# A recommender tower: low parts of the weights subtracted from a PSUM copy, another order of work in its first unit, and an earlier load of w1

## The edit

A low part was x - hi with both operands in SBUF. Now TensorE first copies the high part into PSUM, by a matmul with the identity (`show`, pieces of at most 512 columns, alternating over the two gram banks, the last two pieces of w1 in the layer banks), and VectorE subtracts that copy. Unit 0 has a list of items of its own, in which two look-ups come before the first turn and all ten before the last. w1's place in the arena no longer overlaps the table spots, so its load follows the tables directly, its memset stands at VectorE's start, and w2's load follows w1's. The splits of w2 and w1 stand before unit 0's last turn. ScalarE makes all 8 gram copies of unit 0; VectorE made four. The second load of indices stands after table 6 and the rows of b2 and w3 are loaded after unit 0's grams.

```diff
+    SPLITS = [bank_pieces(c * D) for c in CH] + [bank_pieces(N1 * H2), bank_pieces(4 * H1)]
+    OF_W2, OF_W1 = K, K + 1
...
+        w1_stage = arena[:, W1_AT:W1_AT + CHUNKS * H1]
+        W2_SPOT = (K - SPOTS) % SPOTS
...
+        def shown(s, i):
+
+            if s == OF_W1 and i >= 2:
+                return layer[:, i - 2, :]
+            return grams[:, (split_until(s - 1) + i) % 2, :]
...
         LOOKS_BEFORE = [0, 1, 2, 3, 4, 6, 8, 10]
+        LOOKS_BEFORE_FIRST = [2, 3, 4, 6, 7, 8, 9, 10]
...
+        ITEMS = [order_of(LOOKS_BEFORE_FIRST)] + [order_of(LOOKS_BEFORE)] * (UNITS - 1)
...
             for t in range(4, K):
                 load_table(t)
-            sp.wait_ge(tab_split, K)
+                if t == 6:
+                    sp.dma_start(idx[:, first:, :], by_tile[:, first:, :]).then_inc(idx_in[1], 16)
+            sp.wait_ge(ids_ready, 1)
+            sp.wait_ge(stage_zero, 1)
+            sp.dma_start(w1_stage[:, PACK * H1:], w1_bottom).then_inc(w1_in, 16)
+            for k in range(len(PACKED)):
+                load_w1(k)
+            sp.wait_ge(lo_done, split_until(K - SPOTS))
             sp.dma_start(w2_stage.rearrange("p (k n) -> p k n", k=N1),
                          w2.rearrange("(k p) n -> p k n", p=P)).then_inc(w2_in, 16)
...
-                for item in ITEMS:
+                for item in ITEMS[u]:
+                    if u == 0 and item[0] == "look" and item[1] + 2 < K:
+                        table_high(item[1] + 2)
+                    if u == 0 and item == ("look", K - 2):
+                        w2_high()
+                    if u == 0 and item == ("look", K - 1):
+                        for i in range(len(SPLITS[OF_W1])):
+                            w1_high(i)
                     to_xt(u, item)
...
-                    weights_high()
-                    for n in range(0, FILLS, 2):
+                    for n in range(FILLS):
                         gram_copy(0, n)
...
+            nc.vector.memset(w1_stage[:, 0:PACK * H1], 0.0).then_inc(stage_zero, 1)
             dve.wait_ge(ident_ready, 1)
...
+            def low_part(s, i, lo, x):
+
+                at, width = SPLITS[s][i]
+                dve.wait_ge(hi_shown, split_until(s - 1) + i + 1)
+                nc.vector.tensor_tensor(lo[:, at:at + width], x[:, at:at + width],
+                                        shown(s, i)[0:x.shape[0], 0:width], ALU.subtract).then_inc(lo_done, 1)
+
             def table_low(t):
-                dve.wait_ge(tab_hi_done, t + 1)
-                part = slice(AT[t] * D, (AT[t] + CH[t]) * D)
-                nc.vector.tensor_tensor(tab_lo[:, part], spots[t], tab_hi[:, part].bitcast(f32),
-                                        ALU.subtract).then_inc(tab_split, 1)
+                for i in range(len(SPLITS[t])):
+                    low_part(t, i, tab_lo[:, AT[t] * D:(AT[t] + CH[t]) * D], spots[t])
...
             one_hots(0, 0)
+            one_hots(0, 1)
             table_low(0)
-            for t in range(1, K):
+            table_low(1)
+            for t in range(2, K):
                 table_low(t)
-                if t % 2 == 1:
-                    one_hots(0, (t + 1) // 2)
...
                 one_hots(0, t)
-            weights_low()
+            w2_low()
+            w1_low()
...
+            def show(s, i, hi):
+
+                at, width = SPLITS[s][i]
+                n = split_until(s - 1) + i
+                if n >= 2:
+                    pe.wait_ge(lo_done, min(n - 1, split_until(OF_W1) - 4))
+                rows = hi.shape[0]
+                nc.tensor.matmul(shown(s, i)[0:rows, 0:width], pick[0:rows, 0:rows], hi[:, at:at + width],
+                                 start=True, stop=True).then_inc(hi_shown, 1)
...
+            pe.wait_ge(pad_zero, 2)
+            show_table(0)
             for u in range(UNITS):
                 more = u + 1 < UNITS
-                for item in ITEMS:
+                for item in ITEMS[u]:
+                    if u == 0 and item[0] == "look":
+                        if item[1] + 1 < K:
+                            show_table(item[1] + 1)
+                        else:
+                            show_w2()
                     to_xt(u, item)
+                    if u == 0 and item == ("look", K - 1):
+                        show_w1()
```

More of the change, by code:

```diff
@@ L79, in pieces_until, with bank_pieces, split_until @@
         return u * PER_UNIT + sum(len(PIECES[s]) for s in range(t + 1))
+    PIECE = 512
+    def bank_pieces(width):
+        return [(at, min(PIECE, width - at)) for at in range(0, width, PIECE)]
+    SPLITS = [bank_pieces(c * D) for c in CH] + [bank_pieces(N1 * H2), bank_pieces(4 * H1)]
+    OF_W2, OF_W1 = K, K + 1
+    def split_until(s):
+        return sum(len(p) for p in SPLITS[:s + 1])
     ID_PAIRS = -(-K // 2)
@@ L134, in dlrm_tower @@
         y_sb = sb("y_sb", [P, TILES], f32)
-        y_t = sb("y_t", [TILES, P], f32)
         SPOTS = 3
[L139 to L143, removed]
+        SPOT = [max(CH[t] for t in range(s, K, SPOTS)) * D for s in range(SPOTS)]
+        SPOT_AT = [sum(SPOT[:s]) for s in range(SPOTS)]
+        W1_AT = TWO * J * QX
+        arena = sb("arena", [P, W1_AT + CHUNKS * H1], f32)
+        ids_raw = arena[0:K * UNITS, W1_AT + CHUNKS * H1 - UNIT:W1_AT + CHUNKS * H1].bitcast(i32)
+        spots = [arena[0:RP, SPOT_AT[t % SPOTS]:SPOT_AT[t % SPOTS] + CH[t] * D] for t in range(K)]
+        w1_stage = arena[:, W1_AT:W1_AT + CHUNKS * H1]
+        W2_SPOT = (K - SPOTS) % SPOTS
         def by_column(a, order):
             return a.rearrange(f"q (k {order}) -> q k m p", k=N1, m=N2, p=P)
-        w2_stage = arena[:, CHUNKS * H1:CHUNKS * H1 + N1 * H2]
+        w2_stage = arena[:, SPOT_AT[W2_SPOT]:SPOT_AT[W2_SPOT] + N1 * H2]
         at = 0
         gram_sb = arena[:, at:at + TWO * J * QX].rearrange("p (j x) -> p j x", j=TWO * J)
+        y_t = arena[0:TILES, 0:P]
         at += TWO * J * QX
@@ L156, in dlrm_tower @@
         at += 2 * H2
-        assert SPOTS * SPOT + UNIT <= at and CHUNKS * H1 + N1 * H2 <= SPOTS * SPOT
+        assert at <= W1_AT + CHUNKS * H1 and sum(SPOT) <= W1_AT and N1 * H2 <= SPOT[W2_SPOT] and UNIT <= H1
         scratch = nc.dram_tensor("scratch", [SCRATCH, P, J * QX], f32, kind="Internal")
@@ L194, in dlrm_tower @@
         tab_hi_done = sem("tab_hi_done")
-        tab_split = sem("tab_split")
+        hi_shown = sem("hi_shown")
+        lo_done = sem("lo_done")
         stage_zero = sem("stage_zero")
@@ L199, in dlrm_tower @@
         w_hi_done = sem("w_hi_done")
-        w_split = sem("w_split")
         small_in = sem("small_in")
+        rows_in = sem("rows_in")
         pad_zero = sem("pad_zero")
@@ L238, in dlrm_tower, with order_of @@
         LOOKS_BEFORE = [0, 1, 2, 3, 4, 6, 8, 10]
[L239 to L246, removed]
+        LOOKS_BEFORE_FIRST = [2, 3, 4, 6, 7, 8, 9, 10]
+        def order_of(looks_before):
+            order, looked = [], 0
+            for i, before in enumerate(looks_before):
+                order += [("look", t) for t in range(looked, before)]
+                looked = before
+                order.append(("turn", i))
+                if i == 0:
+                    order.append(("bottom", 0))
+            assert len(order) == K + TURNS + 1
+            return order
+        ITEMS = [order_of(LOOKS_BEFORE_FIRST)] + [order_of(LOOKS_BEFORE)] * (UNITS - 1)
+        A_UNIT = len(ITEMS[0])
         @block.sync
@@ L258, in load_table @@
                 if t >= SPOTS:
-                    sp.wait_ge(tab_split, t - SPOTS + 1)
+                    sp.wait_ge(lo_done, split_until(t - SPOTS))
                 rows = small_tables[t].rearrange("(p c) d -> p (c d)", c=CH[t])
@@ L262, in load_table, with load_w1 @@
                     sp.dma_start(spots[t][part, :], rows[part, :]).then_inc(tab_in[t % SPOTS], 16)
+            def load_w1(k):
+                start, _, cols = PACKED[k]
+                at = sum(sum(1 for j in c for i in range(j)) for _, _, c in PACKED[:k])
+                whole, width = cols[0], len(cols)
+                sp.dma_start(w1_stage[start:start + whole, (PACK - width) * H1:PACK * H1],
+                             w1[at:at + whole * width, :].rearrange("(i c) n -> i (c n)", c=width))\
+                  .then_inc(w1_in, 16)
+                at += whole * width
+                for i in range(cols[0], cols[-1]):
+                    n = cols[-1] - i
+                    sp.dma_start(w1_stage[start + i:start + i + 1, (PACK - n) * H1:PACK * H1],
+                                 w1[at:at + n, :].rearrange("(a c) n -> a (c n)", a=1)).then_inc(w1_in, 16)
+                    at += n
             first = HALVES
@@ L272, in _ @@
             load_table(3)
-            sp.dma_start(idx[:, first:, :], by_tile[:, first:, :]).then_inc(idx_in[1], 16)
             for t in range(4, K):
                 load_table(t)
-            sp.wait_ge(tab_split, K)
+                if t == 6:
[6 more added lines that the diff above has]
```

(120 more changed lines are left out.)

## The program it belongs to

```python
e = jnp.stack([tbl_0[ids[:, 0]], tbl_1[ids[:, 1]],
...
               tbl_25[ids[:, 25]]], axis=1)
all_emb = jnp.concatenate([bottom_output[:, None, :], embeddings], axis=1)
gram = jnp.einsum('bfd,bgd->bfg', all_emb, all_emb)
z = gram[:, _TRIU_I, _TRIU_J]
h = jnp.concatenate([z, r_bottom_output], axis=1)
h = jnp.maximum(h @ W_top1 + b_top1, 0.0)
h = jnp.maximum(h @ W_top2 + b_top2, 0.0)
y = h @ W_top3
```

## The kernel as it stood

| | |
|---|---|
| Median of 3 runs | 370.23 us (369.81 to 372.37) |
| The profiled execution | 370.83 us, its span 369.0 us |
| TensorE matmuls busy | 337.4 us (91% of the span) |
| VectorE busy | 264.7 us (72%) |
| GpSimd busy | 251.2 us (68%) |
| ScalarE busy | 169.0 us (46%) |
| Chain that ended last | TensorE 79%, GpSimd 10%, DMA 4%, issue 3%, VectorE 2% |

### One profiled run, no edit

How to read it: one execution, slowest core, us unless ns; L and a number is a source line. 1 busy time by engine, 2 the same in 40 slices (tenths; PEclk the granted TensorE clock), 3 DMA queues, 4 the chain that set the end, 5 groups by cost and what they waited for, 6 DMA issues and landing times.

```text
span 369.0 us, 10069 instructions
## 1 busy us (share of the span) xinstructions
PE 337.4 (91%) x4289; PEld 329.3 (89%) x4289; DVE 264.7 (72%) x332; ACT 169.0 (46%) x294; POOL 251.2 (68%) x264
## 2 busy tenths in 40 slices
PE   1567875999999999999999999999999999999976
PEld 1566765999999999999999999999999999999965
DVE  5877939499647965698649965696749964795343
ACT  3465342445435454445445444445444543545333
POOL 6888778777777777777777777777777777760000
PEclk9988996899999999999999999999999999999999
DMA  7994551342235222532244222621243122520220
GB/s 193 239 219 110 186 141 51 107 128 58 52 86 150 59 52 60 138 96 60 52 120 123 52 54 58 171 69 52 53 132 95 52 59 67 155 57 2 60 62 2
DMA packets 21497, 34.39 MB, mean 93 GB/s; under 512 B 8013, under 2 KB 15021, under 8 KB 21453
## 3 DMA queue, kind: packets, MB, share of 16 engines
q1 hardware_dynamic: 13131, 16.88, 17.6%
q0 software_dynamic: 8192, 16.79, 17.5%
q10 hardware_dynamic: 130, 0.08, 0.1%
HBM read 28.19 MB, written 5.55 MB: 91 GB/s over the span
## 4 chain that ended last, share of the span: by engine, by line
PE 79%; POOL 10%; DMA 4%; issue 3%; DVE 2%; ACT 1%; SPq 1%; DVEq 0%; POOLq 0%
PE turned L629 19%; PE turned L630 19%; PE grams L703 15%; POOL emb L345 10%; PE turned L610 7%; PE layer L647 4%; PE layer L648 3%; PE layer L649 3%; PE layer L678 2%; PE layer L680 2%; PE layer L679 2%; DMA emb<-tbl,idx 1%; PE layer L600 1%; DMA scratch<-arena 1%; DMA arena<-scratch 1%
## 5 line engine op out<-in xcount | busy, mean ns | idle before, releaser
L345 POOL DMA_INDIRECT emb<-tbl,idx x256 | 250.4, 978 | 78.8 <-issue 76.2
L629 PE MATMUL turned<-hot,tab_hi 125*128 125x256 f32 x656 | 167.8, 294 | 0.0
L630 PE MATMUL turned<-hot,tab_lo 125*128 125x256 f32 x656 | 162.8, 287 | 0.0
L382 ACT ACTIVATE xt<-turned 128x256 f32<-128x256 f32 (+1 forms) x152 | 99.8, 698 | 113.7 <-PE turned L630 88.3
L630 PEld LDWEIGHTS turned<-hot,tab_lo 125*128 125x128 f32 x656 | 128.5, 196 | 0.0
L629 PEld LDWEIGHTS turned<-hot,tab_hi 125*128 125x128 f32 x656 | 128.4, 196 | 0.0
L481 DVE TENSOR_TENSOR hot<-layer,row_f 125x1024 fp32r<-125x1024 f32 (+1 forms) x104 | 115.1, 1171 | 13.7 <-PE layer L600 12.8
L481 DVE TENSOR_TENSOR hot<-id_bank,row_f 125x1024 fp32r<-125x1024 f32 x64 | 74.4, 1214 | 20.7 <-PE id_bank L600 20.1
L703 PE MATMUL grams<-xt 128*53 128x52 f32 x2048 | 60.3, 221 | 4.1 <-ACT arena L388 2.1
L703 PEld LDWEIGHTS grams<-xt 128*53 128x53 f32 x2048 | 56.7, 136 | 7.9 <-ACT arena L388 2.3
L610 PE MATMUL turned<-ident,emb 128*128 128x128 f32 x256 | 40.1, 280 | 17.0 <-DMA emb<-tbl,idx 17.0
(11 more groups left out here) (82 smaller groups left out, 284.6 us busy)
## 6 DMA issues: line engine op xcount, KB each, us to landing
scratch<-arena SPq DMA_DIRECT2D x32, 169.0 KB
emb<-tbl,idx POOLq DMA_INDIRECT x256, 2.5
arena<-tbl SPq DMA_DIRECT2D x9, 448.0 KB
bot_in<-bottom SPq DMA_DIRECT2D x8, 128.0 KB
arena<-scratch SPq DMA_DIRECT2D x8, 78.0 KB
arena<-scratch SPq DMA_DIRECT2D x8, 72.0 KB
arena<-tbl SPq DMA_DIRECT2D x1, 560.0 KB
arena<-w_top SPq DMA_DIRECT2D x1, 512.0 KB, 4.2
```

Of the source, the lines that this page charges most:

```text
L345: pool.indirect_dma_start(emb[:, slot, i, :], None, tables[e], bass.IndirectOffsetOnAxis(ap=idx[:, tile, e:e + 1], axis=0),).then_inc(gath ...
L382: nc.scalar.activation(dst, src, ACT.Copy).then_inc(xt_ready, 1)
L629: nc.tensor.matmul(out, tab_hi[:, part], one, start=(c == 0), stop=False)
L630: last = nc.tensor.matmul(out, tab_lo[:, part], one, start=False, stop=(c == CH[t] - 1))
```

## A guess before measuring

The gather queue was taken to bound the gain: of unit 1's 9 us earlier start about 7 us would last, with TensorE the bound again afterwards and keeping it, giving 363.2 us, range 360.5 to 367.0.

## Measured

The kernel now needs 1.3% less time.

The changed kernel takes 366.15 us (median of 4 runs, 365.56 to 366.72) against 370.15 us before; the ratio is 0.9871, with a 95% interval of 0.9836 to 0.9905. That is 1.3% faster, 4.0 us, within the forecast range and a little over half of the forecast gain of 7. The profiled execution has a span of 364.1 us (369.0 before).

A forecast was written before the change was run, and what follows sets the result against it.

The forecast's parts named there:

- the gather queue: Before unit 1's last turn: its gathers cannot land before about 86.4 us, so they set the gain, about 7 us.
- the gathers' limit before: Unit 1's last turn at 93.4 us, taken as set by its gathers; less 7.0 it gave about 86.4.
- Gathers held by the low parts: First 70 us: SBUF subtractions stretch gathers by about 7.7 us over 50; PSUM operands remove nearly all, less 0.7 for the memset.
- Unit 1 starts near 60 us: TensorE's start of unit 1 moves from 69.4 to near 60 us, which would put its last turn at 84.
- the term for TensorE's side: Unit 1 starts about 9 us earlier on TensorE, but not all of those 9 us last.
- Splits and copies out of the way: Unit 0's end: weights split before the last turn and copies by ScalarE alone let unit 1 start near 60 us.
- The strongest way to a slower kernel: Unit 0 as ping-pong of copy, subtraction, look-up: 13 us more, about 375 us; slower by over 1% had chance 0.04.
- the forecast that landings would shrink: Unit 0's last gather lands about 6 us earlier, and its landing of 5.0 us should shrink.

## Afterwards

### Why the prediction was off in one main step

The forecast was 363.2 us, in a range of 360.5 to 367.0; 366.15 was measured. That it lies in the range is owed to the range's width: the limit that the forecast named, the gather queue, did not set the time.

**What set the time.** The kernel became 4.0 us faster because TensorE runs unit 1's last turn 4.9 us earlier (88.51 instead of 93.40 us); behind that turn every kernel run here needs the same 275.2 to 275.9 us (TensorE was forecast to be never idle from about 70 us on; it waits there for 3.5 us in all before and 3.4 as changed). The turn comes at the later of two moments: when its last gather has landed, 2.6 to 2.8 us after it starts, and 24.0 us after TensorE starts unit 1. Before, these stood at 91.9 and 93.4 us, so a gain of more than 1.5 us needed both to move. The change moved them to 85.2 and 88.5. (The forecast took 93.4 for the gathers' limit before, and so had 86.4 after; the turn was not waiting for them.) That the first had to move is shown by the kernel whose table low parts were again subtracted in SBUF by one instruction a table: the last gather started at 90.53, unit 1 began 3.6 us earlier than before, and it took 371.41 us. That the second then set the time is shown by the kernel that only loads w2 ahead of w1: unit 1 started 2.9 us earlier and it took 363.61.

**Gathers held by the low parts: right, with a second cause left out.** The forecast was that subtractions with all operands in SBUF stretch the gathers beside them, about 7.7 us in all, and that a PSUM operand ends this at the price of 0.7 us for the memset now at the start. With the PSUM operand only the first of the 64 gathers of units 0 and 1 was stretched; that one, beside the memset and the casts behind it, took 1.90 us instead of 1.10 (which of them held it isn't isolated). The last gather of unit 1 started 6.7 us earlier (7.0 was forecast). The step gave all of the relief to the PSUM operand, though. With pieces of 512 columns read from SBUF the last gather started at 85.06, against 90.53 with one instruction a table and 82.42 with the PSUM operand; the shorter instructions that the change brought along gave 5.5 of the 8.1 us between these, and without the PSUM operand the changed kernel took the same 366.11 us. Only with w2 loaded first, when TensorE's path was shorter, was the operand worth something at the end: 363.61 us with it and 366.01 without.

The Trainium skill, "SBUF — State Buffer", section "SBUF: two separate sides", says that VectorE and GpSimd share a port pair as an exclusive lock for a whole instruction, and that a VectorE instruction with two SBUF inputs takes it against a GpSimd operation that reads SBUF. The traces agree: the eight gathers of the kernel before that started during such a subtraction of a table or of w1 took 1.56 to 2.42 us, and each ended 0.80 to 0.82 us after that subtraction did; gathers that started up to 0.1 us ahead of one took 0.94 or 0.95. Beside subtractions that read one operand from PSUM they took 0.94 to 0.95.

**Unit 1 starts near 60 us: the step that failed.** It was the term for TensorE's side, forecast at 9 us and measured at 4.9 (64.48), and with it fell the conclusion that the gather queue would set the gain. What I left out of this term was the order of the loads. w2's load is issued behind w1's 26 loads of the pairs, which keep the issuing queue from 31.50 to 39.46 us, and lands at 48.43, 8.9 us after its issue (4.2 before). TensorE must copy w2's high part before the last look-up, so it waited 3.5 us. It had been busy for 0.31 of the 3.8 us up to 49.6, and ran that look-up and the copies behind it, until 56.1, with a granted clock of 0.55, its lower level of 1.2 GHz for nearly all of it; by my estimate from that clock these 6.5 us would have been 3.6 at the full one. Unit 0's last turn ran 3.6 us later than before (56.22 for 52.65), although its gathers came sooner. With w2 loaded ahead of w1 unit 1 started at 61.63 and the time fell by 2.5 us; the 256 grams (products of the pairs) there took 1.4 us longer, at a granted clock of 0.81, which is most of what still lacked to 60.

**Splits and copies out of the way: right for the copies, not shown for the splits.** From unit 0's last turn to unit 1's start it took 16.7 us before and 8.3 as changed. Four copies given back to VectorE made the kernel 2.4 us slower (368.50). That the earlier splits gained anything isn't shown: with the splits behind the last turn again, but the loads early, unit 1 started 1.7 us sooner and the kernel took 364.49, no longer than as changed. A part of the 8.4 us is TensorE's clock, which the forecast did not have. Before, 160 of unit 0's grams ran at a granted clock of 0.59 (chain of the kernel before: start, us, what):

```profile
62.77 6.61 PE grams L703 x160
```

As changed all 256 took 6.57 at 1.00, so these 160 would take 4.1 by my estimate, 2.5 less. The low clock had moved to the look-up behind the wait for w2.

**The strongest way to a slower kernel** was an exposed half microsecond at each of the 27 pieces that TensorE copies into PSUM, with w2 arriving last. w2 did arrive last. The tables' pieces were hardly exposed, since VectorE made low parts and one-hots without a pause from 18.55 to 39.4 us; the six pieces of w2 and w1 did stand on the chain that ended last, with 2.4 us in all (49.60 to 50.82 and 55.08 to 56.21).

### What to carry to other kernels

Where two chains meet at one point, a change is worth the later of the two before less the later of the two after; read both in the trace ahead of a forecast, down to the loads that feed them. When work is moved ahead of a point in an engine's program, look up when its data land: an engine that runs in order stops there, with work behind it that was ready. An instruction of VectorE with two SBUF operands beside a stream of indirect gathers can, as here, be cut into shorter ones or be given a PSUM operand; how much of that reaches the end is set by the rest of the path.

### What the runs showed of the hardware that was not expected

- Two back-to-back subtractions of 512 columns hold a gather far less than one of 1024 that takes as long: 1.32 us against 1.85, where an undisturbed gather takes 0.94. In that trace the gather ended 0.83 us after the first of the two pieces and 0.23 after the second, so only the first held it.
- Gathers landed later in the changed kernel, beside the earlier loads. Before, the last gather of unit 0's sixth turn started at 37.51 us and its turn, which waited for it, ran at 40.63, 3.1 us on, with a DMA share of 0.84 in that stretch. As changed it started at 32.45 and the turn, waiting for it too, ran at 39.46, 7.0 us on, with a share of 0.87; the forecast that landings would shrink does not hold there. The share alone doesn't explain it: with w2 loaded first the gather started at 32.45 too, and the turn ran without a wait at 37.45, 5.0 us on, with a share of 0.84. The Trainium skill, "DMA: Bandwidth & Descriptors", section "Issuing engines are not separate DMA queues", says that DMAs of all engines run interleaved on the same 16 DMA engines; the longer landing is in keeping with that, but no run here isolates its cause.
- The same 256 grams took 6.57 us with a granted clock of 1.00, and 7.94 with 0.81, in the kernel with w2 loaded first. There TensorE had been busy for 0.77 of 3.1 us up to 48.9 us, and its clock fell to a mean of 0.61 until 53.7.
